# Decoder layer on one core: order of the projection groups in tiles 0 and 1, placing of the context tiles, and PSUM buffers of the weights' transposes

**Trace summary.** The page is one execution under the profiler, slowest core; times in us unless marked ns, Lnnn a source line. Parts: engine busy times, 40 slices in busy tenths (PEclk is TensorE's granted clock), DMA queues, the critical chain, the costliest instruction groups (busy, mean ns, idle before and its releaser), DMA issues.

```text
span 2335.3 us, 45689 instructions
## 1 busy us (share of the span) xinstructions
PE 2098.9 (90%) x18372; PEld 1287.4 (55%) x18402; DVE 1843.9 (79%) x3571; ACT 1322.3 (57%) x2866; POOL 425.4 (18%) x313
## 2 busy tenths in 40 slices
PE   4778889998899999979999997898997799999997
PEld 3435556665466666636666663555664355555543
DVE  7765788886688888668888864677997999995469
ACT  4345667776467777646777754557884344442111
POOL 0000002210231221113112112242111000002049
PEclk9879999999899999989999998899999899999999
DMA  7353332222233222223322211224324456541077
GB/s 272 92 152 80 97 96 60 60 60 57 62 99 79 60 60 60 55 64 78 100 60 60 60 47 55 60 73 137 89 62 140 119 184 198 150 118 55 1 270 271
DMA packets 212804, 230.66 MB, mean 99 GB/s; under 512 B 162032, under 2 KB 162160, under 8 KB 212592
## 3 DMA queue, kind: packets, MB, share of 16 engines
q1 hardware_dynamic: 212592, 227.73, 33.7%
HBM read 130.17 MB, written 59.77 MB: 81 GB/s over the span
## 4 chain that ended last, share of the span: by engine, by line
PE 41%; DVE 29%; ACT 10%; issue 6%; DMA 6%; POOL 2%; SPq 1%; DVEq 0%; ACTq 0%; POOLq 0%
DVE pT L1433 5%; DVE negmax L1416 4%; PE ps L775 4%; PE ps L711 3%; PE ps L712 3%; PE ps L713 3%; ACT prob L1050 3%; PE ps L940 2%; PE ps L941 2%; PE ps L942 2%; DVE q_sb L1384 2%; PE ps L808 2%; PE ps L740 2%; PE ps L743 2%; PE ps L809 2%
## 5 line engine op out<-in xcount | busy, mean ns | idle before, releaser
L1050 ACT ACTIVATE prob<-ps,ebias,sc 128x512 f32<-128x512 f32 (+7 forms) x512 | 424.3, 834 | 121.8 <-DVE ebias L1418 120.2
L1416 DVE TENSOR_REDUCE negmax<-ps 128x1 f32<-128x768 f32 (+7 forms) x384 | 362.7, 945 | 86.6 <-PE ps L743 85.7
L1433 DVE TENSOR_TENSOR pT<-ps,pT 128x384 f16<-128x384 f32 (+2 forms) x640 | 350.4, 589 | 77.8 <-ACT pT L1064 76.7
L1064 ACT ACTIVATE pT<-ps 128x384 f16<-128x384 f32 (+2 forms) x640 | 300.3, 524 | 82.5 <-PE ps L775 79.2
L740 PE MATMUL ps<-k_sb,q_sb 128*128 128x512 f16 (+3 forms) x768 | 253.0, 331 | 26.9 <-ACT prob L1050 17.1
L783 PE MATMUL ps<-v_sb,pT 128*128 128x64 f16 x2304 | 243.4, 193 | 13.0 <-ACT o_sb L1072 12.1
L775 PE MATMUL ps<-id_f,prob 128*128 128x128 f32 x1664 | 236.1, 278 | 20.6 <-DVE pT L1433 18.6
L743 PE MATMUL ps<-k_sb,q_sb 128*128 128x512 f16 (+3 forms) x768 | 249.1, 330 | 0.0
L808 PE MATMUL ps<-woT,oT 128*128 128x512 f16 x512 | 202.2, 395 | 48.8 <-DMA oT<-o_hl 42.9
L784 PE MATMUL ps<-v_sb,pT 128*128 128x64 f16 x2304 | 243.4, 193 | 0.0
L785 PE MATMUL ps<-v_sb,pT 128*128 128x64 f16 x2304 | 243.4, 193 | 0.0
(11 more groups left out here) (234 smaller groups left out, 4436.2 us busy)
## 6 DMA issues: line engine op xcount, KB each, us to landing
cx<-in_ctx_dram SPq DMA_DIRECT2D x64, 512.0 KB, 4.2
x<-in_x_dram SPq DMA_DIRECT2D x32, 512.0 KB, 3.6
x_dram<-x SPq DMA_DIRECT2D x32, 512.0 KB, 3.3
x1l<-x_dram SPq DMA_DIRECT2D x32, 512.0 KB, 3.3
x_dram<-x1l SPq DMA_DIRECT2D x29, 512.0 KB, 2.6
x2l<-x_dram SPq DMA_DIRECT2D x28, 512.0 KB, 5.2
out_dram<-x2l SPq DMA_DIRECT2D x28, 512.0 KB, 4.0
xa<-in_x_dram SPq DMA_DIRECT2D x24, 512.0 KB, 4.3
```

Source lines behind the costliest of these rows:

```text
L1050: A(prob[:, slot, 512 * j:512 * j + width], src, ACT.Exp, scale=col(CEXP), bias=ebias[:, slot, j:j + 1], accum_out=rsum[:, h:h + 1]).then_ ...
L1064: A(pT[:, slot, 0, keys, :], psT[:, blocks, :], ACT.Copy).then_inc(pT_hi, 1)
L1416: V.tensor_reduce(negmax[:, slot, 0:heads], src, AX_X, ALU.max, negate=True).then_inc(max_ready, heads)
L1433: V.tensor_tensor(pT[:, slot, 1, keys, :], psT[:, blocks, :], pT[:, slot, 0, keys, :], ALU.subtract)\
```

**Starting point.**

- time, median of 3: 2336.15 us (2335.95 to 2338.48)
- profiled execution: 2337.13 us, its span 2335.3 us
- TensorE (PE) busy: 2098.9 us, 90%
- VectorE (DVE) busy: 1843.9 us, 79%
- ScalarE (ACT) busy: 1322.3 us, 57%
- GpSimd (POOL) busy: 425.4 us, 18%
- mean granted TensorE clock: 0.961 of full speed

**Computes.**

```python
def attn(x, wq, bq, wk, bk, wv, bv, wo):          # 16 query heads, 2 key/value heads of 64
    q, k, v = (projections of x plus biases)
    attn = softmax(where(causal, q @ k.T * 64 ** -0.5, -inf))
    return (attn @ v) @ wo.T

x = x + attn(layernorm(x), ...)                    # x: (4, 1024, 1024) float32
x = x + fp8_dequant(layernorm(x)) @ fp8_dequant(ctx_2048) + mask     # one scale for each operand
logits = layernorm(x) @ router_w + router_b        # 16 experts
G, idx = top_k(softmax(logits).T, 256)             # each expert takes 256 tokens
x = x + scatter_add(G * (layernorm(x)[idx] @ expert_w + expert_b))
```

**Patch.** In tiles 0 and 1 of each batch both query groups come first, then the two groups of the output projection, then the group of keys or values. Two contexts in one tile, which tiles 24 to 27 had, are now in tiles 7, 14, 15 and 23, with the second one four pairs behind the first. The first ten weight transposes go over four pairs of PSUM banks in place of two, and those of the output weights stand between the steps of the first query group in place of the steps of the values. The magnitude reductions of the first phase all follow the query groups, three for each; those of tiles 0 to 3 are at pairs 2, 3, 5 and 6 in place of 1, 3, 5 and 7. Two steps of the expert weights in tile 28 are at pairs 4 and 6.

```diff
--- before.py
+++ after.py
@@ -358,7 +358,7 @@
         out_stored = [sem(f"out_stored{j}") for j in range(5)]
 
         def w_bank(r):
-            return (S_BANK if r < 10 else T_BANK) + 2 * (r % 2)
+            return 2 * (r % 4) if r < 10 else T_BANK + 2 * (r % 2)
 
         def x3_slot(g):
             return (g + 1) % SLOTS
@@ -375,7 +375,7 @@
                 return [("o", 0, (1, 2, 3)), ("o", 1, (4, 5, 6))]
             q = 2 * (i % NARROW)
             if i < 2:
-                plan = [("q", q, (0,)), ("o", 0, (1, 2)), ("o", 1, (3, 4)), ("kv"[i], 1, (5,)), ("q", q + 1, (6, 7))]
+                plan = [("q", q, (0, 1)), ("q", q + 1, (2,)), ("o", 0, (3, 4)), ("o", 1, (5,)), ("kv"[i], 1, (6, 7))]
             elif i < QT - 1:
                 plan = [("q", q, (0, 1)), ("o", 0, (2, 3)), ("o", 1, (4, 5)), ("q", q + 1, (6, 7))]
             else:
@@ -389,6 +389,7 @@
         qk_n = {("k", 0, 0): 0}
         v_n = {(0, 0): 0}
         v_prior = {n: min(n, 1) for n in range(PAIRS + 1)}
+        qk_prior = {0: 1}
         for et in range(PAIRS):
             qk_n["q", 0, 0, et] = et + 1
         for t in range(NT):
@@ -401,6 +402,7 @@
                     n = qk_n["k", b, half] = len(qk_n)
                 elif kind == "v":
                     n = v_n[b, half] = len(v_n)
+                    qk_prior[n] = len(qk_n)
                 else:
                     n = 2 * (t - 1) + arg
                 if kind in "qk":
@@ -434,9 +436,15 @@
 
             return g % UNITS >= UNITS - 2 and g < B * UNITS - 2
 
+        def we_at(i):
+            return (4, 6) if i == NARROW else (2, 5)
+
         LAST = B * UNITS - 1
-        contexts = {t: [t - NARROW] if t < (B - 1) * QT else
-                    [2 * t - 28, 2 * t - 27] if t < (B - 1) * QT + NARROW else [t] for t in range(NARROW, NT)}
+        doubles = (QT - 1, 2 * QT - 2, 2 * QT - 1, 3 * QT - 1)
+        contexts = {}
+        for t in range(NARROW, NT):
+            n = sum(map(len, contexts.values()))
+            contexts[t] = [n, n + 1] if t in doubles else [n]
         MAGS = 24
         final_order = [5, 6, 0, 7, 8, 1, 9, 10, 2, 11, 12, 3, 13, 14, 4] + list(range(15, NT))
         from_dram = [g for g in final_order if g < NT - 4]
@@ -696,8 +704,12 @@
 
             def w_transposes(r):
                 rows = wq_raw[:, r, :] if r < 8 else w_raw[:, r - 8, :] if r < 10 else wo_raw[:, r - 10, :]
-                if r >= 2:
+                if 4 <= r < 10:
+                    pe.wait_ge(wT_lo, r - 3)
+                elif r >= 10:
                     pe.wait_ge(wT_lo, r - 1)
+                elif r >= 2:
+                    pe.wait_ge(x0T_lo, QT)
                 for d in range(DT):
                     last = nc.tensor.transpose(ps[:, w_bank(r) + d // 4, ds(d % 4 * P, P)], rows[:, d * P:(d + 1) * P], id_f[:])
                 last.then_inc(wT_done, 1)
@@ -868,15 +880,15 @@
             pe.wait_ge(wT_lo, 10)
             for d in range(DT):
                 qk_step(ps[:, S_BANK, :], 0, k_cols, d)
-            pe.wait_ge(wo_loaded, 16)
             for s in range(8):
                 v_step(ps[:, S_BANK + 2, :], 0, s)
-                w_transposes(10 + s)
-            pe.wait_ge(wT_lo, 18)
+            pe.wait_ge(wo_loaded, 16)
             for et in range(PAIRS):
                 pe.wait_ge(qt_ready, et)
                 for d in range(DT):
                     qk_step(ps[:, S_BANK + 1 - et % 2, :], 0, q_cols(et), d)
+                    if et == 0:
+                        w_transposes(10 + d)
             pe.wait_ge(v_lo, 1)
             for g in range(2):
                 unit_scores(g)
@@ -1114,10 +1126,10 @@
                         x_high(t)
                     if t >= NARROW:
                         for k, n in enumerate(contexts[t]):
-                            if p == 1 + 3 * k:
+                            if p == 1 + 4 * k:
                                 scale_ctx(n)
-                    if b == B - 1 and i >= NARROW and p in (2, 5):
-                        we_high(2 * (i - NARROW) + p // 5)
+                    if b == B - 1 and i >= NARROW and p in we_at(i):
+                        we_high(2 * (i - NARROW) + we_at(i).index(p))
                     group_end(t * PAIRS + p)
 
                 for p in range(PAIRS):
@@ -1153,6 +1165,7 @@
             act.wait_ge(wo_scales, 1)
             for r in range(10, 18):
                 w_high(r)
+            act.wait_ge(wT_done, 18)
             for et in range(PAIRS):
                 evacuate_qk(S_BANK + 1 - et % 2, ("q", 0, 0, et))
             exponentials(0)
@@ -1387,6 +1400,7 @@
             def scale_v(b, half, bank):
                 n = v_n[b, half]
                 dve.wait_ge(v_done, n + 1)
+                dve.wait_ge(q_lo, qk_prior[n])
                 V.scalar_tensor_tensor(out=qt[:].rearrange("p (t q) -> p t q", q=P),
                                        in0=ps[:, bank, :].rearrange("p (t q) -> p t q", q=P), scalar=col(ALPHA),
                                        in1=bv_b[:].unsqueeze(1).broadcast_to([P, 4, P]), op0=ALU.mult, op1=ALU.add)\
@@ -1533,13 +1547,13 @@
                         o_low(t, 0)
                     if t >= NARROW:
                         for k, n in enumerate(contexts[t]):
-                            if p == 2 + 3 * k:
+                            if p == 2 + 4 * k:
                                 ctx_magic(n)
-                    elif p % 2:
+                    elif p in (2, 3, 5, 6):
                         per = (NT + DT - MAGS) // NARROW
-                        tile_max(MAGS + t * per + p // 2)
-                    if b == B - 1 and i >= NARROW and p in (2, 5):
-                        we_low(2 * (i - NARROW) + p // 5)
+                        tile_max(MAGS + t * per + (2, 3, 5, 6).index(p))
+                    if b == B - 1 and i >= NARROW and p in we_at(i):
+                        we_low(2 * (i - NARROW) + we_at(i).index(p))
                     if t >= 2:
                         w = t - 2
                         if p == 1:
@@ -1580,16 +1594,14 @@
 
             output_scales()
             split_k(0, 0)
+            scale_v(0, 0, S_BANK + 2)
+            split_v(0, 0)
             for r in range(8):
                 w_low(10 + r)
-                if r == 6:
-                    scale_v(0, 0, S_BANK + 2)
-                    split_v(0, 0)
-                tile_max(r)
             for et in range(PAIRS):
                 split_q(0, 0, et)
-                for k in range(2):
-                    tile_max(8 + 2 * et + k)
+                for k in range(3):
+                    tile_max(3 * et + k)
 
             def context_scales():
                 dve.wait_ge(mag_used, NT + DT + 2)
```

**After the run.** Run time went down by 3.0%.

| | before | after |
|---|---|---|
| time, median | 2336.05 us (2333.75 to 2338.48) | 2265.99 us (2261.39 to 2269.93) |
| ratio | | 0.9699, 95% interval 0.9678 to 0.9720 |
| span of the profiled execution | 2335.3 us | 2268.1 us |
| TensorE busy, and idle (span less busy) | 2098.9 us, 236.4 us | 2081.6 us, 186.5 us |
| mean granted TensorE clock | 0.961 | 0.967 |

The kernel is 70 us faster. Of the 67.2 us between the spans, 49.9 us are idle time of TensorE and 17.3 us are busy time, with the same 18,372 matmuls recorded.

A forecast was written before the change was run, and what follows sets the result against it. The prediction took attention as bound by TensorE nearly everywhere, and by waits stalling it in the short tiles. Its terms, -38 - 8 - 8 + 3 = -51 us, perhaps a few more from the clock, gave 2284 us, range 2264 to 2308.

The forecast's parts named there:

- The output projection's wait for the transposed attention output, oT: Tiles 0 and 1: starting the output projection at pair 3, behind a whole query group, hides about 38 us of 42.9.
- The clock: Whole kernel: perhaps a few more us gained, outside the sum, from a clock that no longer falls after idle stretches.
- VectorE blocked by its reductions in batch 0: Tiles 0 and 1, batch 0: TensorE's 13.8 us wait behind VectorE's blocked reductions shrinks by about 8 us.
- One context per tile in batch 3: Last batch's four short tiles: one context each, not two, saves about 8 us; the long tiles have room.
- The first phase: Before attention: transposes gain about 4 us, output weights' loop perhaps 12; 24 reductions on two buffers eat it, 3 us loss.
- The strongest case against the forecast: Reductions stretch the first phase by 25 us, freed waits return behind ScalarE and VectorE in short tiles: 2345 us; slower 0.02.

**Why the prediction was right, and where its sum was short.**

The main cause of the measured gain is the order of the projection groups in tiles 0 and 1 of each batch. Alone it took the kernel from 2337.9 to 2283.6 us, 54 of the 70 us. The second cause is where the magnitude reductions stand in tiles 0 to 3: with both, and nothing else of the change, the kernel took 2264.4 us, and with the whole change 2266.0 us. The first phase and the table of contexts together bring nothing that the measurement resolves. The forecast was 2284 us, 2264 to 2308, by a sum of -51 us; the direction was right and the time lies in the range, near its lower end. By steps:

- **The output projection's wait for the transposed attention output, oT (forecast -38 us): right in mechanism, and in size for the wait itself.** The kernel waited 42.9 us for oT in all, and 2.5 us with the change. Over the attention, tiles 0 to 31, these were seven waits of 40.5 us together; with the order alone none is left, and TensorE's idle time fell by 40.8 us (135.8 to 95.0). That is a balance: its wait for VectorE's copy of the transposed probabilities grew by 12.0 us (13.3 to 25.3), and its waits for ScalarE fell by 10.6 us.
- **The clock (forecast "perhaps a few more", not in the sum): mis-sized.** With the order alone the same 14,900 matmuls took 12.1 us less busy time, at a granted clock of 0.98 in place of 0.96. With the whole change it is 16.4 us (1499.7 to 1483.4). Behind a wait of 5.4 us for oT the kernel before ran its 512-column matmuls at 0.61 to 0.63 us each, 0.42 us from start to start, which is the lower of the clock's two levels, 1.2 GHz; at the upper one, 2.4 GHz, they take 0.38 us, with starts 0.21 us apart. The same holds behind all seven waits for oT, of 5.2 to 6.1 us: 6 to 12 such matmuls each, 67 in all, which at 0.21 us more each is about 14 us, an estimate from these rows. So these removed waits gave back more than themselves, 12.1 us beside 40.8 us in the balance. Not all of the clock follows the waits: in tile 7 TensorE's idle time is 3.3 us before and with the order alone, yet its busy time rose from 71.0 to 73.5 us and the granted clock fell from 1.00 to 0.96; why stays open. The Trainium skill's page "TensorE: Matmul & The Clock Gate", section "What's actually happening", gives the gate these two levels and says that the idle engine gets the lower; the trace agrees, with 0.63 us behind the wait of 5.4 us.

```profile
1411.61 0.61 PE L808 MATMUL ps<-woT,oT 128*128 128x512 f16 x1 [5.44 <-DMA oT<-o_hl]
1412.01 0.63 PE L809 MATMUL ps<-woT,oT 128*128 128x512 f16 x1
1412.43 0.63 PE L810 MATMUL ps<-woT,oT 128*128 128x512 f16 x1
```

- **VectorE blocked by its reductions in batch 0 (forecast -8 us): mis-sized, because two waits cover one another.** Alone the new places gave 9 us, near the forecast; on top of the new order they gave 19 us (2283.6 to 2264.4). At pair 1 of tile 1 VectorE waited 6.5 us for a load while TensorE waited 5.9 us for oT (timelines of the kernel before). Taking away either wait leaves the other: with the order alone tiles 0 to 3 lost 4.1 us and tile 1 became 4.1 us longer, with the places alone they lost 12.3 us, with both 24.2 us.

```profile
206.18 0.61 PE L808 MATMUL ps<-woT,oT 128*128 128x512 f16 x1 [5.86 <-DMA oT<-o_hl]
...
208.86 1.22 DVE L1257 TENSOR_REDUCE amc<-cx 128x1 f32<-128x1024 f32 x1 [6.45 <-DMA cx<-in_ctx_dram]
```

- **One context per tile in batch 3 (forecast -8 us, since the DMA queue's wait for GpSimd held later transposes back, and "the long tiles have room"): the path was wrong and the room was not there.** Alone the table gave 19 us: 30.0 us less in tiles 24 to 27 and 10.1 us more in tiles 7, 15 and 23. The queue's wait for GpSimd did fall, from 82.9 to 12.4 us, but TensorE's waits for the transposes, oT, in tiles 24 to 27 stayed, 10.7 and 10.6 us. What fell was its waits for ScalarE, 17.0 to 3.3 us: ScalarE had stood 32.4 us in these tiles for the load of the second context, with its evacuations behind. But the new order makes tiles 24 and 25 just as short without the table, 85.9 us against 85.8 us with it, though ScalarE stands 14.4 us there (17.4 us before): that wait has left the path. Beside the order and the places of the reductions the table is worth 10 us in tiles 24 to 27 and costs 11 us in tiles 7, 15 and 23, so the step's 8 us came to nothing. Long tiles have room on average; the place taken, pairs 5 and 6 of the last tile of a batch, stands just ahead of the key and value groups that the next batch waits for. TensorE's wait for the keys at that boundary rose from 2.0 to 4.6 us in each of the three tiles (here tile 7: the kernel before in 491.9:566.2 us, then the kernel after in 472.9:551.1 us), 8 of the 11 us:

```profile
PE ps L740 <- DVE k_sb L1374: 2.0, 1, 2.0
```
```profile
PE ps L752 <- DVE k_sb L1387: 4.6, 1, 4.6
```

Tile 14, which has two contexts as well but no such groups, takes 58.0 us with and without. That the place is the cause was not tried by a run.
- **The first phase (forecast: transposes 4 us less, output weights' loop 12 us less, then all of it eaten, 3 us of loss): right in mechanism and balance, with both sides of the sum too small by about as much.** The reduction of the output weights starts 4.3 us earlier (58.92 against 63.24 us), the first half of the queries is stored 18.3 us earlier (89.21 against 107.49 us), and the first row maximum comes 3.7 us later (152.12 against 148.40 us). So 18.3 us were gained where 16 were forecast, and from there to the first row maximum it took 62.9 us in place of 40.9, 22.0 us more where the forecast had 60 against 41 (its own 5.4 us for two reductions gives 65 for 24). The 24 reductions that now follow the query groups hang on two buffers of about 4.2 us reload, 8 us for three, and TensorE, done with the queries, waits 17.7 us for VectorE's half of the last ones. In the whole time this phase alone is not resolved: 2338.8 us against 2337.9 us. Putting eight of them back between the output weights, as the one edit on the kernel after, brought the first row maximum to 135.9 us and the kernel to 2249.4 us, 17 us faster than the change as it stands.

The strongest case against the forecast, that freed waits come back behind ScalarE and VectorE in the short tiles, did not happen: TensorE's idle time in tiles 8 and 9 fell from 16.7 to 6.0 us.

Summed by what each brought behind the one before: order -54, reductions in tiles 0 to 3 -19, first phase and contexts +2, which is within the spread of the runs: together about -72 us, against 70 us measured between the two kernels side by side.

**What to carry to other kernels.**

Put independent work between the hand-over of a result to a DMA transpose and the first use of it: here one line of group order, with one wait that it needs, gave most of the gain. An engine that stands for a load can be hidden behind another wait, so judge two such waits together, by tiles and not by sums of waits. Before moving work behind a phase that is otherwise bound, count its loads against its buffers (here 5.4 us for two reductions on two buffers), and move only as many as the phase can carry.

**What the runs showed that was not expected.**

- The loads of 512 KB into the two buffers took 4.2 us to land (median of 64; 4.0 us for the 23 in 90:152 us of the kernel after), and the pace behind the query groups was the same whether three or two reductions hung on them: 8 us for three and 5.4 us for two, 2.7 us each. The Trainium skill's page "DMA: Bandwidth & Descriptors", section "Anatomy of one DMA — SWDGE (gpsimd) path", has a fit of 2.0 us and bytes by 436e9 a second; by it 524,288 bytes would land in 3.2 us, an estimate for a DMA of another path. The measured 4.2 us decides.
- The clock's part was 12.1 us for 40.8 us of idle time removed. The matmuls behind each of the seven waits for oT, of 5.2 to 6.1 us, ran at the lower level; in the new order the same groups did not wait.
